# P times V of the first four heads two heads later, and the V copy ahead of the second normalisation

## The edit

On TensorE, `values(b, 0)` moves from slot 5 to slot 7, behind that slot's scores. On ScalarE, `v_copy` moves from slot 3, ahead of the exp, to slot 2, between the exp and `normalise2`.

```diff
@@ ScalarE, step
                             nmaxT_copy(s)
                         if u.live():
                             oT_copy(u)
-                    if hd == 3 and i.lag(1).live():
-                        v_copy(i.lag(1))
                     if hd == 4 and r.live():
                         z3T_copy(r)
...
                         exp_scores(b, hd)
                     if hd == 0 and i.lag(1).live():
                         second_parts(i.lag(1))
-                    if hd == 2 and r.live():
-                        normalise2(r)
+                    if hd == 2:
+                        if i.lag(1).live():
+                            v_copy(i.lag(1))
+                        if r.live():
+                            normalise2(r)
@@ TensorE, step
                     if hd == 1 and u.live():
                         values(u, 1)
-                    if hd == 5 and b.live():
-                        values(b, 0)
                     if hd == 0 and q.live():
                         ranks(q)
                     if hd == 6:
...
                         if i.live():
                             project_qk(i)
+                    if hd == 7 and b.live():
+                        values(b, 0)
```

## The program it belongs to

```python
h = _L0_tok_ref(x, L0_tok_W, L0_tok_b)                 # 5 taps, 128 -> 128
h = h + _L0_attn_ref(_layernorm(h, axis=-1), ...)      # 8 heads of 16, causal, T = 252
h = h + _L0_ffn_ref(_layernorm(h, axis=-1), ...)       # top-1 of 8 experts

# within the attention
attn = jnp.einsum('bthd,bshd->bhts', q, k) * scale
attn = jnp.where(causal[None, None], -jnp.inf, attn)
attn = jax.nn.softmax(attn, axis=-1)
out = jnp.einsum('bhts,bshd->bthd', attn, v).reshape(B, T, D)
out = out @ w_out + b_out
```

## The kernel as it stood

| | |
|---|---|
| time, median of 3 runs | 599.95 us (598.05 to 600.18) |
| the profiled execution, its own time | 598.74 us |
| its span in the profile | 597.0 us |
| busy in the span: TensorE, VectorE, GpSimd, ScalarE | 80%, 69%, 65%, 60% |
| TensorE busy from 120 to 430 us of the span (310 us, granted clock 1.00) | 281.81 us |
| VectorE, GpSimd, ScalarE busy there | 243.78, 232.74, 225.58 us |
| idle time of TensorE before the first matmuls of P times V, whole span | 21.3 us |

### Its profile

How to read it: one execution, slowest core, us unless ns; L and a number is a source line. 1 busy time by engine, 2 the same in 40 slices (tenths; PEclk the granted TensorE clock), 3 DMA queues, 4 the chain that set the end, 5 groups by cost and what they waited for, 6 DMA issues and landing times.

```text
span 597.0 us, 17443 instructions
## 1 busy us (share of the span) xinstructions
PE 477.4 (80%) x4393; PEld 402.7 (67%) x4393; DVE 410.5 (69%) x1589; ACT 355.8 (60%) x910; POOL 390.1 (65%) x766
## 2 busy tenths in 40 slices
PE   5788889899999898999989889999887517766660
PEld 4576677777887777778877777788675316555550
DVE  4666368777888777777887777778885444766550
ACT  1434367767777777677767776777766305554430
POOL 4212456777677777777777777777777523777774
PEclk9687699999999999999999999999999657998875
DMA  2333344454334344433333444433320135555530
GB/s 80 88 105 99 95 125 135 140 152 123 117 116 122 107 121 127 126 114 114 115 114 114 119 125 123 122 105 106 109 87 29 37 106 161 174 150 153 148 98 19
DMA packets 67456, 67.44 MB, mean 113 GB/s; under 512 B 35139, under 2 KB 58447, under 8 KB 67410
## 3 DMA queue, kind: packets, MB, share of 16 engines
q1 hardware_dynamic: 60498, 53.92, 31.5%
q0 software_dynamic: 6336, 12.47, 6.5%
q10 hardware_dynamic: 576, 0.53, 0.3%
HBM read 40.46 MB, written 26.48 MB: 112 GB/s over the span
## 4 chain that ended last, share of the span: by engine, by line
PE 46%; POOL 14%; issue 14%; DVE 13%; DMA 5%; DVEq 3%; ACT 2%; SPq 1%; POOLq 1%; ACTq 0%
PE ps L1016 11%; PE ps L1036 7%; POOL rstd L493 5%; PE ps L1083 5%; PE ps L1070 4%; PE ps L1060 3%; PE ps L1058 3%; DMA out_dram<-y,tile_in 3%; POOL P L478 3%; DVE stats L790 2%; DVEq L304 2%; PE ps L1086 2%; PE ps L1124 2%; DVE nmax L746 2%; POOL out_dram L555 2%
## 5 line engine op out<-in xcount | busy, mean ns | idle before, releaser
L746 DVE TENSOR_REDUCE nmax<-ps 126x3 f32<-126x378 f32 x256 | 139.2, 546 | 69.4 <-PE ps L1060 69.0
L570 ACT ACTIVATE P<-ps 126x378 f32<-126x378 f32 x256 | 121.3, 486 | 59.1 <-PE ps L1072 59.0
L478 POOL TENSOR_SCALAR_AFFINE_SELECT P<-P 126x252 f32<-126x252 f32 x256 | 113.8, 463 | 64.5 <-ACT P L570 63.2
L555 POOL DMA_INDIRECT out_dram<-y,tile_in x70 | 68.9, 985 | 35.6 <-DVE y L979 20.0
L1016 PE MATMUL ps<-tok_w_sb,xT 128*126 128x128 f32 x640 | 87.8, 289 | 1.6 <-DMA tok_b_sb<-in_L_tok_b_dram 1.6
L1016 PEld LDWEIGHTS ps<-tok_w_sb,xT 128*126 128x126 f32 x640 | 83.0, 205 | 2.1 <-DMA tok_b_sb<-in_L_tok_b_dram 2.0
L528 POOL DMA_INDIRECT bins<-rec,slot x64 | 67.3, 1051 | 22.8 <-issue 16.3
L1070 PE MATMUL ps<-Q,K 99*126 99x252 bf16 x256 | 74.5, 292 | 0.9 <-ACT P L570 0.9
L1060 PE MATMUL ps<-causal,ident_bf 126*126 126x252 bf16 x256 | 71.1, 278 | 0.0
L1058 PE MATMUL ps<-K,Q 96*126 96x252 bf16 x256 | 70.9, 277 | 0.0
L1083 PE MATMUL ps<-P,V 126*32 126x252 f32 x512 | 42.7, 389 | 21.3 <-POOL P L478 21.3
(11 more groups left out here) (164 smaller groups left out, 1219.7 us busy)
## 6 DMA issues: line engine op xcount, KB each, us to landing
splits<-parts SPq DMA_DIRECT2D x96, 126.0 KB, 2.2
Q<-splits SPq DMA_DIRECT2D x96, 126.0 KB
K<-splits SPq DMA_DIRECT2D x96, 126.0 KB
tile_in<-bins SPq DMA_DIRECT2D x70, 129.0 KB, 2.1
xt<-in_x_dram SPq DMA_DIRECT2D x32, 128.0 KB, 2.2
out_dram<-y,tile_in POOLq DMA_INDIRECT x70, 2.4
experts<-in_L_ffn_W_dram SPq DMA_DIRECT2D x2, 512.0 KB
bins<-rec,slot POOLq DMA_INDIRECT x64
```

The source lines that it names most:

```text
L478: g.affine_select(out=diag, in_=diag, compare_op=ALU.is_ge, fill=0.0, base=0, pattern=[[0, 2], [1, HALF]], channel_multiplier=-1).then_inc ...
L555: g.indirect_dma_start(out.rearrange("b t u -> (b t) u"), bass.IndirectOffsetOnAxis(ap=tile_in[:, t.r % RING, IDCOL:REC].bitcast(I32), axi ...
L570: a.activation(P[0:HALF, hd, :], ps[0:HALF, TRN + hd % 2, 0:TRI], ACT.Exp).then_inc(exp_sb, 1)
L746: v.tensor_reduce(nmax[0:HALF, b.r % 2, :, 0, hd], ps[0:HALF, NAT + hd % 2, 0:TRI].rearrange("p (c s) -> p c s", c=3), AX.X, ALU.max, nega ...
```

## A guess before measuring

TensorE sets the pace, busy 282 of 310 us; ending its 0.6 us wait over 32 batches gives 19 us, at most 21 to 23, less a few for the z chain: 17 us gained, 583 us, range 573 to 593.

## On the chip

Run time went down by 4.3%.

The kernel takes 573.82 us after the change (median of 4 runs, 572.27 to 575.27) and took 599.56 us before in the same comparison (598.05 to 600.18). The ratio is 0.9574, with a 95% interval from 0.9539 to 0.9609, so it is faster by 25.7 us. The profiled execution took 572.87 us, with a span of 571.0 us.

The account below looks back on a forecast made before the run.

Parts of the forecast that it names:

- the mask wait: TensorE at first-half P times V: idle until GpSimd has masked the fourth head's P, 13.8 us in 23 steps.
- The size of that wait: TensorE's idling at first-half P times V: 0.6 us times 32 batches, 19 us, at most 21 to 23 with start and end.
- the chain through the norm factors and z: Up to z's transpose: some 0.2 us of slack, then it sets the step; a few microseconds off, leaving 17 us gained.
- The V copy's swap: On ScalarE: removes nothing; normalisations (0.87 us) and V copy (0.36 us) gate the same transpose, so the 10.0 us wait stays.
- The moved matmuls: First-half P times V on TensorE: 0.85 us only shifted to where ScalarE copies Q and K, blocking no exp.
- The last row maximum: On VectorE: it and the q and k copy come earlier, which gives VectorE slack; no size given.
- The slower outcome: Q and K projection no earlier: moved 0.85 us stands in full, less 0.6 us; 0.25 times 32 gives 608 us; slower 0.05.

## Looking back

### Why the prediction was right, and where its sizes were off

The main cause of the 25.7 us: TensorE runs its list in order and stood still once in every step of the pipeline, of which each of the 32 sequences has one, at P times V of the first four heads: GpSimd had not yet set the masked part of the fourth head's P to zero. Moving that work two slots later, alone, took 20.8 us off; leaving it in place and having GpSimd make the mask ahead of the norm factors took 22.2 us off. Two different ways to end one wait give the same gain, so it is the wait. The Trainium skill, in Perfetto Trace Analysis, Optimization Strategy, gives the general procedure: find the gaps between an engine's slices, determine which semaphore blocks there, and have that dependency start sooner. The runs agree, with 22.2 us for the mask made sooner, and show that a later consumer does as well here.

The forecast was 17 us gained and 583 us, with a range from 573 to 593. The 573.82 us lie just inside its lower end. The place and the direction of the gain were foreseen; that the size still fell inside the range was partly luck, as every term of the sum that missed was too low.

- **That TensorE sets the pace and the mask wait is lost time: right.** It was 13.1 us in 22 steps before, and is gone after. A step went from 13.29 to 12.56 us.

- **The size of that wait, 0.6 us a step or 19 us in all: a little too small.** The two runs that end it alone gave 20.8 and 22.2 us. That is within the 21 to 23 us, or just under, that the forecast named as the most with the first and last steps. With the mask made earlier the steady step itself went from 13.29 to 12.61 us, by 0.68 us. The forecast took the idle time from the matmul records. Rows of one step before, with P times V (L1083) and the two transposes ahead of it (L1118), show how that falls short:

```profile
290.74 0.38 PE L1118 MATMUL ps<-ident,cn 126*128 126x126 f32 x2
...
291.69 0.63 PE L1083 MATMUL ps<-P,V 126*32 126x252 f32 x8 [0.57 <-POOL P L478]
```

  With the mask made earlier, P times V follows the same two transposes without a wait:

```profile
274.46 0.38 PE L1118 MATMUL ps<-ident,cn 126*128 126x126 f32 x2
...
274.76 0.63 PE L1083 MATMUL ps<-P,V 126*32 126x252 f32 x8
```

  From start to start it is 0.95 us with the wait and 0.30 without, so the wait cost 0.65 us in this step, where the idle time says 0.57. The Trainium skill, in Perfetto Trace Analysis, Tensor Engine Instruction (MATMUL, LD_WEIGHTS), says that a matmul's end in the profile is an estimate and not observed. The rows fit that: without a wait, P times V starts 0.08 us ahead of the recorded end of the transposes. The idle time of the weight loads of P times V gives nearly the same from 120 to 420 us: 17.6 us over 22 steps before and 4.1 over 24 after the change, 0.63 us a step less.

- **A few microseconds off, as the chain through the norm factors and z has only 0.2 us of slack: the step that failed.** z stands for the rows of the first layer norm, from which Q and K are projected. 19 us were cut to 17 for it. In one step after the change z ended at 286.93 us and its transpose loaded weights at 286.99: little slack, as foreseen, but from 120 to 420 us the weights waited for z in one step only, 0.2 us in all. With P times V moved alone they waited in 10 of the steps, 2.6 us in all. In such a step one half of z takes longer:

```profile
287.68 0.59 DVE L804 TENSOR_SCALAR z<-h,mv,rstd 126x128 f32<-126x128 f32 x1
...
288.26 0.36 DVE L804 TENSOR_SCALAR z<-h,mv,rstd 126x128 f32<-126x128 f32 x1
...
288.67 0.20 PEld L1026 LDWEIGHTS ps<-ident,z 126*128 126x128 f32 x2 [0.28 <-DVE z L804]
```

  In the step after the change each half took 0.34 us. The kernel before has such a long half too (0.58 us, at 144.66 us), but there the transpose's weights came 1.23 us behind z. So moving P times V removed the slack, with the V copy moved or not, and a long z then costs time; in the whole change that befell one step only. What makes z longer was not isolated.

- **The V copy's swap removes nothing: wrong beside the other edit.** The forecast held that copy and normalisation both gate the transpose of the second layer norm's rows, whichever comes last. Both do, and the wait stayed under another name, but with the copy first it fell from 0.43 to 0.36 us a step. Alone, the swap gave no gain (ratio 1.0016, 0.9996 to 1.0037; a step of 13.27 us for 13.29): part of the 0.07 us came back in the mask wait further down the step, which grew from 0.60 to 0.63 us. On top of the moved P times V the ratio went from 0.9657 to 0.9574, by 5.0 us, or 4.3 by the medians. There the step went from 12.70 to 12.56 us, some 4.4 us over 32, and most of that is the wait for z that ended with it, 0.1 us a step. On top of the earlier mask the swap gave 4.0 us by the ratios and 2.9 by the medians, but only 0.7 us of it shows in the steady step (12.61 to 12.59 us); where the rest comes from is open.

- **The moved matmuls fill time in which ScalarE is busy and block no exp: right.** In one step after the change they run from 289.45 to 290.30 us, while ScalarE copies and rounds Q and K (289.11 to 290.67). From 120 to 420 us ScalarE's exp waited 37.0 us for TensorE before and 9.0 us after.

- **The last row maximum comes earlier, which gives VectorE slack: the first half is right.** VectorE's row maxima waited 69.0 us for TensorE in the whole span before and 35.0 after; what slack in VectorE was worth, no run shows. GpSimd's idle time moved too: ahead of the masks it fell from 63.2 us to 15.0, and ahead of the norm factors it rose from 45.3 us to 77.9. In the steady stretch TensorE's matmuls no longer wait for it.

- **The slower outcome, 608 us if z and its copy held the Q and K projection back:** did not happen; the Q and K projection no longer stands behind P times V and starts every 12.56 us in place of 13.29.

The step's 0.72 us times 32 is 23.1 us; the other 2.6 us lie outside the steady stretch. There the granted clock of TensorE from 60 to 120 us differs, 0.91 before and 1.00 after:

```profile
60.00:120.00 60.00, 51.87 (x503) 44.17 (x503) 39.92 (x143) 37.48 (x91) 35.42 (x80) 0.91 0.42 123
```

```profile
60.00:120.00 60.00, 56.05 (x586) 47.73 (x586) 47.48 (x169) 43.87 (x108) 39.53 (x92) 1.00 0.50 146
```

These are the windows view of the kernel before and of after (length, then busy time and instructions of TensorE, its weight loads, VectorE, ScalarE and GpSimd, then clock, DMA share, GB/s). A mean of 0.91 means that part of this stretch ran at the lower level, 1.2 in place of 2.4 GHz. With the V copy moved alone, which keeps the mask wait, it is 0.94; in the three other variants, without the wait, 1.00. That the wait has a part in the lower clock is likely from these six profiles; no run isolated it.

### What to carry to other kernels

A short wait that an in-order engine meets once in every step costs its length times the steps; it can be ended at either side, by having the producer do that item first or by putting the consumer behind work that is ready. Size a TensorE stall from the starts of matmuls, with the wait and without it, rather than from recorded ends. A change that measures nothing alone can count beside another edit, as the V copy's did: try it again there, and look in the steady step whether the gain lies where the argument puts it.

### What was not expected of the hardware

Behind the V copy, the transpose started later than behind the normalisation. The chain of waits with P times V moved alone, the V copy last:

```profile
298.11 0.27 ACT V L604
298.38 0.24 issue
298.62 0.41 PE ps L1135 x2
```

The chain after the change, the normalisation last:

```profile
295.94 0.89 ACT rec L640 x2
296.83 0.04 issue
296.87 0.43 PE ps L1136 x2
```

From the recorded end of ScalarE's work to the transpose's start it is 0.24 us in the first and 0.04 us in the second. Whether this comes from the copy itself, which reads PSUM where the normalisation reads SBUF, or from the order in which TensorE takes its several waits, was not tried.
